# Last feed-forward: three weight reads issued in the experts' block, and the first weights issued right behind the input

### Which function is being tuned?

```python
x = x + jnp.tanh(g_xattn[0]) * _L0_xattn_ref(_layernorm(x, axis=-1), ctx_2048, ...)
...
x = x + jnp.tanh(g_ffn[3]) * _L3_ffn_ref(_layernorm(x, axis=-1), ...)

def _L3_ffn_ref(hidden_states, router_w, gate_up_proj, down_proj, ...):
    logits = x @ router_w.T
    top_vals, top_idx = jax.lax.top_k(logits, 1)
    ...
    gate_up = jnp.einsum('eth,ehf->etf', xr, gate_up_proj)
    gate, up = jnp.split(gate_up, 2, axis=-1)
    routed = jnp.einsum('etf,efh->eth', up * jax.nn.silu(gate), down_proj)
    shared = jax.nn.silu(x @ shared_gate_w) * (x @ shared_up_w) @ shared_down_w
    return (shared + routed.sum(axis=0)).reshape(orig_shape)
```

### What does the change do?

At the start the synchronising engine issues the first weights (wk and wq) ahead of its wait for x, not behind it. In the last feed-forward the reads for tiles 3, 4 and 5 move from the end of the shared expert's block, on GpSimd, to the beginning of the experts' block, on the same engine.

```diff
@@ start
             @block.sync
             def _(sp):
+                loads.issue(sp)
                 sp.wait_ge(c.x_in, 16)
-                loads.issue(sp)
@@ experts3
             @block.gpsimd
             def _(pool):
-                for m in range(experts.RING, T):
-                    pool.wait_ge(outputs, m - experts.RING + 1)
+                for m in range(3, T):
+                    wait(pool, outputs, m - experts.RING + 1)
                     experts.fetch(c, m)
@@ ffn3, scatter
             pool.wait_ge(x_in, 16)
-            for m in range(3, experts.RING):
-                experts.fetch(c, m)
```

### Where does the old version spend its time?

One profiled execution on the slowest core, in us unless ns is written; L12 is line 12 of the kernel. 1 busy time (PEld: TensorE's weight loads), 2 busy tenths in 40 slices (PEclk: granted clock), 3 DMA queues, 4 the chain that ended last, 5 costly groups with the idle time before them and its releaser, 6 DMA issues. The chain is left out here.

```text
span 1768.0 us, 24081 instructions
## 1 busy us (share of the span) xinstructions
PE 1434.3 (81%) x8078; PEld 990.7 (56%) x8078; DVE 1050.7 (59%) x2523; ACT 714.4 (40%) x1393; POOL 526.3 (30%) x760
## 2 busy tenths in 40 slices
PE   5999985599999759766777549848889999986697
PEld 3666654255555545442333337426678778874596
DVE  4676753522222253587888462668999898874223
ACT  3454541111111321149888312047667676641110
POOL 1121210000000010101111131558888898843111
PEclk8899996699999879885555559969999999987899
DMA  5000000322322001018999725401100010005482
GB/s 203 1 0 0 0 0 23 86 84 83 99 88 63 0 21 61 9 33 155 179 189 181 184 92 171 143 24 49 60 25 25 25 37 1 1 1 202 168 318 89
DMA packets 182094, 140.33 MB, mean 79 GB/s; under 512 B 143117, under 2 KB 161389, under 8 KB 179693
## 3 DMA queue, kind: packets, MB, share of 16 engines
q1 hardware_dynamic: 175980, 105.13, 24.1%
q0 software_dynamic: 5728, 33.95, 5.5%
q10 hardware_dynamic: 288, 0.00, 0.0%
HBM read 94.09 MB, written 9.31 MB: 58 GB/s over the span
## 5 line engine op out<-in xcount | busy, mean ns | idle before, releaser
L2283 POOL TENSOR_SCALAR qs<-qs,neg_mean,rstdh 128x128 f32<-128x128 f32 x384 | 217.6, 580 | 3.4
L869 PE MATMUL psum<-xT,wgu 128*128 128x512 f32 x384 | 175.1, 600 | 2.2 <-PEq L817 2.2
L2865 DVE TENSOR_REDUCE m<-psum 128x1 f32<-128x1024 f32 x128 | 151.8, 1220 | 29.0 <-PE psum L2789 26.9
L2835 ACT ACTIVATE pi<-psum,nb,sq 128x1024 uint16<-128x1024 f32 x128 | 153.0, 1200 | 21.5 <-POOL nb L2853 20.5
L244 POOL TENSOR_TENSOR rstd<-ve,mhalf 128x4 f32<-128x4 f32 x16 | 16.4, 1024 | 484.9 <-DVE ve L226 484.9
L902 DVE TENSOR_TENSOR hT<-psum,silu 128x512 f32<-128x512 f32 x48 | 33.2, 691 | 184.0 <-ACT silu L892 184.0
L892 ACT ACTIVATE silu<-psum 128x512 f32<-128x512 f32 x48 | 28.7, 597 | 217.7 <-PE psum L869 217.7
L869 PEld LDWEIGHTS psum<-xT,wgu 128*128 128x128 f32 x384 | 73.9, 193 | 76.0 <-issue 73.6
L2789 PE MATMUL psum<-kT,qT 64*128 64x512 bf16 x256 | 76.3, 595 | 26.3 <-ACT pi L2835 23.3
L1803 POOL TENSOR_TENSOR rstdh<-veh,mhalf 128x4 f32<-128x4 f32 x40 | 40.3, 1007 | 187.3 <-DVE veh L1712 187.3
L175 PE MATMUL psum<-ident,norm 128*128 128x128 f32 x144 | 34.4, 429 | 74.2 <-ACT norm L264 65.1
(11 more groups left out here) (375 smaller groups left out, 3215.1 us busy)
## 6 DMA issues: line engine op xcount, KB each, us to landing
experts<-in_L_w SPq DMA_DIRECT2D x16, 608.0 KB, 6.3
wgu<-in_L_gu SPq DMA_DIRECT2D x30, 256.0 KB, 2.6
by_row<-L_comb SPq DMA_DIRECT2D x16, 384.0 KB, 4.2
by_row<-L_comb SPq DMA_DIRECT2D x16, 256.0 KB, 4.1
raw<-in_L_wproj SPq DMA_DIRECT2D x8, 512.0 KB, 3.5
L_outs<-xg SPq DMA_DIRECT2D x31, 128.0 KB, 2.8
wd<-in_L_dn SPq DMA_DIRECT2D x24, 128.0 KB, 2.5
L_wq<-in_L_wq SPq DMA_DIRECT2D x1, 2048.0 KB, 7.8
```

What stands on the lines that cost most here:

```text
L869: last = nc.tensor.matmul(c.psum[:, 2 * half + side, :], wgu[:, u, k, side * P:(side + 1) * P], c.xT[:, k, half * HALF:(half + 1) * HALF], ...
L2283: last = g.tensor_scalar(part, part, neg_mean[:, n % 2, col:col + 1], rstd[:, n % 2, col:col + 1], ALU.add, ALU.mult)
L2835: nc.scalar.activation(pi[:, h % RING2, :], c.psum[:, 2 * ((i * H + h) % 3):2 * ((i * H + h) % 3) + 2, :].rearrange("p b n -> p (b n)"), A ...
L2865: g.tensor_reduce(m[:, h:h + 1], c.psum[:, 2 * ((i * H + h) % 3):2 * ((i * H + h) % 3) + 2, :], XY, ALU.max).then_inc(max_ready, 1)
```

### How long did it take before?

| what | value |
|---|---|
| median of the timed runs | 1777.42 us |
| the profiled execution's own time | 1769.8 us |
| its span | 1768.0 us |
| TensorE busy | 1434.3 us (81%) |
| VectorE busy | 1050.7 us (59%) |
| ScalarE busy | 714.4 us (40%) |
| GpSimd busy | 526.3 us (30%) |
| granted TensorE clock, mean of the run | 0.855 of full speed |
| context read (1 MB): issue, and time to landing | 0.82 us, 7.2 us |
| x read (1 MB): issue, and time to landing | 1.33 us, 9.6 us |
| weights wk (0.5 MB) and wq (2 MB): issue | 10.94 us and 11.33 us |
| reads of the experts' weights (L956), median time to landing | 9.3 us, 15 reads |

### What was expected?

Near its end the kernel was taken as bound by a block boundary waiting for three reads on GpSimd's queue. Boundary 11.2, clock 1.7 and start 2 sum to 15 us, from 1777.4 to 1762 us, range 1756 to 1768.

### Faster or slower?

Run time went down by 0.84%.

The kernel after takes 1761.09 us, the median of four runs (1757.01 to 1763.47); the kernel before, in the same comparison, 1777.1 us. The ratio is 0.9916 with a 95% interval of 0.9897 to 0.9934, so 14.9 us less by the ratio (11.7 to 18.3); the two medians lie 16.0 us apart.

What follows compares the result with a forecast made beforehand.

Steps and rivals of the forecast that it cites:

- The boundary, minus 11.2 us: Between the shared expert's block and the experts': with no reads in flight, transposes begin near 1650.7, not 1661.87: minus 11.2 us.
- The clock, minus 2.6 us or nothing: At the experts' 30 transposes: clock more likely than not stays at 2.4 GHz, minus 2.6 us or nothing, counted 1.7.
- The moved reads cost little: In the experts' block: the reads start 4 us later, land by about 1664.5, before tile 3's products at 1668 or later.
- The start, minus 2 us: At the layernorm's block: wk and wq issued behind x fill nearly idle DMA engines from 10 to 12 us, minus 2 us.
- The strongest way to end slower: Moved reads land after tile 3's turn, later ones follow late, x shares bandwidth with 2.5 MB of weights: 1784 us.
- The sum: Over the whole kernel: 11.2 + 1.7 + 2 = 15 us less, from 1777.4 to 1762 us.

### Why the prediction held

The measured gain was 14.9 us (11.7 to 18.3), and by the profiles some four fifths of it come from one place (11.7 of 14.3 us). The main cause: the block in which the shared expert is computed did not end before three weight reads, 4.7 MB on GpSimd's queue, had landed, and no engine computed in that time: the DMA engines were full until about 1.8 us ahead of the next block's first work. With the reads issued behind the boundary, the idle time between the shared expert's last row and the experts' transposes fell from 12.0 us (9.4 us in a second profile) to 0.3 us. Three reads of 128 KB each, added in their place, left 2.0 us; two of the large reads put back brought 6.6 us. With this part of the change alone the kernel took 1764.3 us against 1774.3.

**The boundary, minus 11.2 us.** The forecast: without the reads in flight the transposes begin 0.8 us behind the shared expert's last row, not 12.0. The mechanism is right, and the size a little low: they began 0.32 us behind it. The 1.26 us of TensorE idle time that the forecast names for the next boundary don't by themselves give its 0.8 us; that is the distance there between the last VectorE row and the next product (1748.30 to 1749.09). In the traces 11.7 us of gap went against the first profile, and 9.1 us against the second: the forecast took the gap of one profile as fixed. It is the difference of two streams. GpSimd's reads end the block 15.2 to 15.4 us after their first issue in all three profiles of kernels that have three large reads there, while the shared expert ends earlier or later (58.9 or 61.0 us from the layernorm's start) by how long the router's products ahead of it take (4.4 to 4.6 us, or 7.0 us at 1.2 GHz).

**The clock, minus 2.6 us or nothing.** The forecast: with a short gap the clock stays at 2.4 GHz, which about halves the transposes. It came, though half of 6.32 us would be 3.2, not 2.6: they took 3.47 us, 2.85 us less. With TensorE idle for 1.77 us the clock stayed at 2.4 GHz in all three profiles with this boundary, and from the first transpose to the first expert product it took 3.69 us. In the profiles of the kernel before it was 6.23 and 6.03 us, and 5.15 us with the start alone changed, where the clock rose within the transposes. Together the two terms were put at 12.9 us (the clock's by its chance, 1.7); the stretch from the layernorm to the first expert product measured 76.8 us before and 65.1 us after, the means of two profiles each: 11.7 us. With the router equally fast on both sides it would be 11.7 + 2.5 = 14.2 us (an estimate from the first profile's gap and transposes), with it equally slow 11.3 us (76.44 to 65.1).

**The moved reads cost little.** The forecast: they start later but land ahead of the turn of the fourth tile, the first that needs them. Right: from the first expert product to the end it is 99.9 us in all eight profiles. The reads are issued later, but TensorE never waited for them.

**The start, minus 2 us.** The forecast: the first weights, issued behind x without a wait, fill 2 us in which the DMA engines were nearly idle. Right in mechanism, a little low in size: the engines are full there now (a share of 1.10 where it was 0.15), and the first product of the first attention comes at 24.4 to 25.5 us in the five profiles with the change, and at 27.3 to 27.6 in the three without, 2.6 us less in the mean. x was hardly delayed by the 2.5 MB queued behind it: it landed 9.9 to 11.1 us after its issue in the five profiles with the change, and 9.6 to 10.4 us in the three without. In the kernel after, the context, x, wk and wq landed at 8.4, 11.4, 12.7 and 17.6 us, in the order of their issue. The page "DMA: Bandwidth & Descriptors" of the Trainium skill says, under "Queues, rings and completion order", that each DMA engine takes descriptors in ring order; this case's trace agrees, with those four times.

**The strongest way to end slower**, at 1784 us, was that the moved reads land too late for the fourth tile and each later one after them, and that x is starved by the weights behind it. Neither came about: the tail stayed at 99.9 us, and x lost 0.3 us in the mean of the profiles.

**The sum.** 15 us were forecast, and 1762 us; the marks give 11.7 + 2.6 = 14.3 us, and the timed runs 14.9 us (11.7 to 18.3) and, once more, 15.6 us (11.2 to 20.2). That it fits so closely is in part luck: the error of 1.2 us in the terms of the boundary and the clock and that of 0.6 us in the start's partly cancel, and the share of the boundary moves by some 3 us with the router's clock. Open: with the experts' part alone 8.9 us were timed (6.0 to 11.9) where its stretch gives 11.4 or more. The interval holds that only at its edge, and no profile ties the rest to the change: the long part between the start and the last feed-forward, with instructions that no kernel here alters, varies by 8 us between profiles. It was 1569.2 us in the mean with the start's change (five profiles) and 1566.4 without (three). A cost of the start's change in there is not shown, and not excluded either; the start alone timed between 4.1 us less and 1.4 us more.

### What carries over to other kernels?

Large indirect reads that GpSimd issues as a prefetch near the end of a block were not free here: the boundary waited until they had landed. If the next block needs them only later, and its own first work covers their time, issue them as its first instructions. The gain to expect is the idle time between the block's last compute row and the next block's first one, here 12.0 or 9.4 us down to 0.3. It should be read from more than one profile, since either stream can shift. A boundary's cost doesn't end with the idle time: a gap that lets TensorE's clock fall is paid again in the work behind it, here up to 2.5 us on 3.7 (from the first transpose to the first expert product).

### What did the runs show of the hardware?

- Reads in flight on SP's queue did not hold a boundary. In the kernel before, wk and wq (2.5 MB) were issued at 10.94 and 11.33 us, and the next block's first instruction came at 12.69 us with the reads still in flight (wq took 7.8 us to land). On GpSimd's queue 4.7 MB held one for 12.0 us (9.4 in a second profile). The reads on SP's queue were plain, and those on GpSimd's indirect; no run parts the queue from the kind of read.
- The clock was not settled by the idle time alone. Between the transposes of the context and those of x, TensorE idles for about 5.4 us in every profile. The two windows below, of the kernel after and of the same kernel once more, have the same work, and the clock is 1.00 in one and 0.50 in the other. It stayed at 1.00 through that pause in two of the eight profiles. Behind 1.77 us it had not fallen in any of three profiles, and at 3.47 us it had, in one.

```profile
16.00:20.00 4.00, 2.43 (x11) 1.82 (x12) 2.36 (x11) 2.78 (x6) 1.75 (x4) 1.00 0.95 320
```

```profile
16.00:20.00 4.00, 2.44 (x11) 1.82 (x12) 2.35 (x11) 2.79 (x6) 1.75 (x4) 0.50 0.94 307
```
